# A transformer layer on 8 cores: the row load in four parts, and TensorE waiting for all of them

## What was changed

The rows are loaded in four parts of two tiles (128 KB each), parts 0 and 2 issued by SyncE and parts 1 and 3 by ScalarE, each with a semaphore of its own. VectorE's statistics and ScalarE's normalising wait for their own part. VectorE's early operations are reordered: the marks of the heads come ahead of the statistics, and the operations on the weight column come behind the normalising. TensorE warms up with 12 matmuls where it had 14, and waits for all four parts before the aligned block. VectorE clears three tiles of V where it cleared two, and ScalarE five where it cleared six.

```diff
--- before.py
+++ after.py
@@ -51,6 +51,7 @@
 EPS = 1e-5
 SHIFT_LIMIT = 40.0
 FETCH_BLOCK = 256
+CLEARED_BY_DVE = 3
 LOW_RANK_PARTS = [slice(0, HC // 2), slice(HC // 2, HC)]
 
 
@@ -135,7 +136,7 @@
 W_AT = [17, 25]
 FFN_T_AT = 43
 FFN_H_AT = 45
-WARM_UP = [14, 2, 1, 2]
+WARM_UP = [12, 2, 1, 2]
 
 
 def build(nc, x_in, rot, ent, fast_b, w_fc, w_proj, u_in, v_in, gate, out):
@@ -240,7 +241,7 @@
         projected = sb("projected", [P, QT_TILES, C])
         y = sb("y", [P, OT, C])
 
-        s_x = [sem(f"s_x{i}") for i in range(2)]
+        s_x = [sem(f"s_x{i}") for i in range(len(STEPS))]
         s_wr = sem("s_rot_ent_loaded")
         s_fbu = sem("s_fast_b_and_u_loaded")
         s_lw = sem("s_low_rank_weights_loaded")
@@ -326,13 +327,17 @@
 
 
         def load_rows(engine, i):
-            engine.dma_start(X[:, OT * i:OT * (i + 1), :],
-                             x_in[OWN * i:OWN * (i + 1), :].rearrange("(p t) c -> p t c", p=P)).then_inc(s_x[i], 16)
+
+            half, part = divmod(STEP * i, OT)
+            engine.dma_start(X[:, STEPS[i], :],
+                             x_in[OWN * half:OWN * (half + 1), :].rearrange("(p t) c -> p t c", p=P)[:, part:part + STEP, :]
+                             ).then_inc(s_x[i], 16)
 
 
         @block.sync
         def _(sp):
             load_rows(sp, 0)
+            load_rows(sp, 2)
             for column, src in ((rot_c, rot), (ent_c, ent)):
                 sp.dma_start(column[:, :], src.rearrange("h (d o) -> (h d) o", o=1)).then_inc(s_wr, 16)
             sp.dma_start(fbT[:, :], fast_b.rearrange("a b -> b a"), allow_slow_non_contiguous=True).then_inc(s_fbu, 16)
@@ -433,12 +438,13 @@
         def _(act):
 
             load_rows(act, 1)
+            load_rows(act, 3)
             act.wait_ge(s_zero, 2)
-            nc.scalar.copy(V[:, STEP:, :, :].rearrange("p t h v -> p (t h v)"),
-                           zero[:, :].to_broadcast([P, (TILES - STEP) * H * VW])).then_inc(s_vz, 1)
-
-            act.wait_ge(s_x[0], 16)
+            nc.scalar.copy(V[:, CLEARED_BY_DVE:, :, :].rearrange("p t h v -> p (t h v)"),
+                           zero[:, :].to_broadcast([P, (TILES - CLEARED_BY_DVE) * H * VW])).then_inc(s_vz, 1)
+
             for i, tiles in enumerate(STEPS[:OT // STEP]):
+                act.wait_ge(s_x[i], 16)
                 act.wait_ge(s_stat, i + 1)
                 for t in range(TILES)[tiles]:
                     nc.scalar.activation(XN[:, t, :], X[:, t, :], ACT.Identity, bias=nmr[:, t:t + 1],
@@ -493,6 +499,8 @@
             warm_up(WARM_UP[0], o_bank)
             pe.wait_ge(s_const, 1)
 
+            for loaded in s_x:
+                pe.wait_ge(loaded, 16)
 
 
             pe.addr_align(FETCH_BLOCK, offset=0, max_nops=0)
@@ -772,7 +780,7 @@
             ch = Chain(dve, c_pre)
             nc.vector.memset(warm[:, :], 0.5).then_inc(s_warm, 1)
             nc.vector.memset(QS[:, PARTS + 1:, :], 0.0).then_inc(s_preset, 1)
-            nc.vector.memset(V[:, 0:STEP, :, :].rearrange("p t h v -> p (t h v)"), 0.0).then_inc(s_vz, 1)
+            nc.vector.memset(V[:, 0:CLEARED_BY_DVE, :, :].rearrange("p t h v -> p (t h v)"), 0.0).then_inc(s_vz, 1)
 
 
             measured, aggregated = {}, {}
@@ -829,32 +837,35 @@
                 dve.wait_ge(s_wc, 2)
                 nc.vector.tensor_scalar(head_w[:, :], head_mask[:, :], wabs[:, 0:1], None, ALU.mult).then_inc(s_hw, 1)
 
+            first_heads()
+            other_heads()
             dve.wait_ge(s_x[0], 16)
-            for t in (0, 1, 2):
-                statistics(t)
+            statistics(0)
+            statistics(1)
             aggregates(0)
+            dve.wait_ge(s_x[1], 16)
+            statistics(2)
+            variances(0)
             statistics(3)
-            variances(0)
-            dve.wait_ge(s_x[1], 16)
+            aggregates(1)
+            dve.wait_ge(s_x[2], 16)
             statistics(4)
-            aggregates(1)
+            variances(1)
             statistics(5)
-            variances(1)
-            statistics(6)
             aggregates(2)
             neg_mean(0)
+            dve.wait_ge(s_x[3], 16)
+            statistics(6)
+            variances(2)
             statistics(7)
-            variances(2)
             aggregates(3)
             neg_mean(1)
             variances(3)
-            first_heads()
+            norm(2)
+            norm(3)
             w_column()
-            norm(2)
-            other_heads()
             w_magnitude()
             w_first_heads()
-            norm(3)
             w_by_head()
 
             dve.wait_ge(s_sq, 1)
```

## The computation

```python
# x: 4 x 1024 x 128, 16 heads of 8 channels; w_fc 512 x 128, w_proj 128 x 512
def attention(x, rot, ent):
    v = x.reshape(B, T, 16, 8).transpose(0, 2, 1, 3)
    q, k = v * rot, v * ent
    return softmax(q @ k.T / sqrt(8)) @ v
def bitlinear(x, w):
    scale = clip(mean(abs(w), axis=1), 1e-5)
    return x @ (clip(round(w / scale), -1, 1) * scale).T
def ffn(x):
    h = bitlinear(x, w_fc) + gate * (x @ v.T @ fast_b.T @ u.T)
    return bitlinear(relu(h) ** 2, w_proj)
x = x + attention(layernorm(x), rot, ent)
x = x + ffn(layernorm(x))
```

## The kernel as it stood

| | |
|---|---|
| time, median of 3 runs | 88.14 us (87.95 to 89.15) |
| time of the profiled execution | 88.08 us |
| its span on the slowest core (core 5) | 86.4 us |
| spans of all cores | 85.4 to 86.4 us |
| granted TensorE clock | 1.000 on seven cores, 0.996 on core 5 |
| busy share of TensorE, ScalarE, VectorE, GpSimd | 90%, 82%, 47%, 24% |
| chain that ended last | TensorE 47%, ScalarE 38%, DMA 5%, VectorE 4% |

### One profiled run, no edit

How to read it: one execution, slowest core, us unless ns; L and a number is a source line. 1 busy time by engine, 2 the same in 40 slices (tenths; PEclk the granted TensorE clock), 3 DMA queues, 4 the chain that set the end, 5 groups by cost and what they waited for, 6 DMA issues and landing times.

```text
span 86.4 us, 1719 instructions; the slowest of 8 cores (85.4 to 86.4 us)
## 1 busy us (share of the span) xinstructions
PE 77.3 (90%) x688; PEld 29.8 (35%) x688; DVE 40.7 (47%) x124; ACT 70.9 (82%) x84; POOL 20.5 (24%) x40
## 2 busy tenths in 40 slices
PE   2998894699999989999999998898899989999970
PEld 1332332222323233221331311312255344568960
DVE  4368899999699300004119300020365054548450
ACT  4946714999999999999998999999999999607630
POOL 5919203000556999940000000000000000000030
PEclk9999999999999999999999999999999999999998
DMA  0719000006889697400000000000000000000003
GB/s 0 232 21 261 0 0 11 0 8 72 144 152 169 158 133 198 77 0 4 0 8 0 0 0 0 0 0 0 0 8 0 0 8 0 0 0 0 0 0 121
DMA packets 4138, 3.85 MB, mean 45 GB/s; under 512 B 1424, under 2 KB 2976, under 8 KB 4128
## 3 DMA queue, kind: packets, MB, share of 16 engines
q1 hardware_dynamic: 3984, 3.45, 19.8%
q10 hardware_dynamic: 144, 0.26, 0.9%
HBM read 1.09 MB, written 0.26 MB: 16 GB/s over the span
## 4 chain that ended last, share of the span: by engine, by line
PE 47%; ACT 38%; DMA 5%; DVE 4%; issue 2%; DVEq 0%; ACTq 0%
ACT E L456 36%; PE psum L605 18%; PE psum L522 9%; PE psum L585 7%; DMA X<-in_x 5%; PE psum L657 4%; PE psum L660 4%; ACT XN L444 2%; DVE bn L781 2%; PE psum L635 1%; PE psum L653 1%; DVE XT L861 1%; ACT squares L449 1%; PE psum L621 1%; PE psum L629 1%
## 5 line engine op out<-in xcount | busy, mean ns | idle before, releaser
L456 ACT ACTIVATE E<-psum 128x1024 f32<-128x1024 f32 (+2 forms) x64 | 57.8, 1025 | 0.9 <-PE psum L585 0.4
L605 PE MATMUL psum<-E,V 128*32 128x256 f32 (+1 forms) x376 | 34.0, 464 | 0.0
L585 PE MATMUL psum<-QT,KT 64*128 64x512 bf16 (+1 forms) x128 | 14.7, 327 | 1.7 <-ACT E L456 1.7
L605 PEld LDWEIGHTS psum<-E,V 128*32 128x32 f32 x376 | 9.0, 108 | 14.2 <-issue 8.6
L428 POOL TENSOR_TENSOR y<-projected,X 128x256 f32<-128x256 f32 x1 | 0.7, 724 | 45.3 <-ACT projected L474 45.3
L585 PEld LDWEIGHTS psum<-QT,KT 64*128 64x128 bf16 x128 | 4.3, 94 | 19.7 <-ACT E L456 19.4
L522 PE MATMUL psum<-Q_with_shift,K 32*128 32x512 f32 x56 | 8.0, 639 | 1.4 <-ACT E L456 1.2
L483 PE MATMUL psum<-warm 128*128 128x512 bf16 x19 | 7.5, 556 | 1.5 <-DVE warm L773 1.5
L989 DVE COPY o_sb<-psum 128x256 f32<-128x256 f32 (+1 forms) x3 | 1.5, 513 | 9.0 <-PE psum L605 9.0
L1021 DVE COPY uT<-psum 16x512 f32<-16x512 f32 x1 | 0.7, 679 | 9.9 <-PE psum L629 9.9
L406 POOL COPY V<-XN 128x128 f32<-128x128 f32 (+1 forms) x6 | 2.0, 371 | 12.7 <-DVE QS L910 8.9
(11 more groups left out here) (122 smaller groups left out, 79.0 us busy)
## 6 DMA issues: line engine op xcount, KB each, us to landing
KT<-KS SPq DMA_DIRECT2D x6, 256.0 KB, 4.5
QT<-QS SPq DMA_DIRECT2D x6, 128.0 KB, 3.9
X<-in_x ACTq DMA_DIRECT2D x1, 256.0 KB, 4.4
X<-in_x SPq DMA_DIRECT2D x1, 256.0 KB, 4.2
w_fc<-in_L_ffn_w_fc SPq DMA_DIRECT2D x1, 256.0 KB, 4.2
w_proj<-in_L_ffn_w_proj SPq DMA_DIRECT2D x1, 256.0 KB, 4.4
out<-y SPq DMA_DIRECT2D x2, 128.0 KB, 1.8
u_sb<-in_L_ffn_u SPq DMA_DIRECT2D x1, 32.0 KB, 5.1
```

The costliest lines, as they stand in the source:

```text
L456: nc.scalar.activation(E[:, at:at + banks, :].rearrange("p k n -> p (k n)"), psum[:, HALF * first:HALF * (first + banks)], ACT.Exp, bias=s ...
L585: last = nc.tensor.matmul(bank(unit_bank(n) + bk)[:, width * i:width * (i + 1)], KT[rows, x, P * jt:P * (jt + 1)], QT[rows, x, P * tiles[0 ...
L605: last = nc.tensor.matmul(o_bank[VW * h:VW * (h + 1), columns], V[:, jt, HG * g + h, :], E[:, at, width * i + of_unit.start:width * i + of ...
```

## Measured

New time over old: 0.9885, so faster.

| | before | after |
|---|---|---|
| time, median | 88.42 us (87.95 to 89.15, 6 runs) | 87.38 us (86.84 to 88.05, 6 runs) |
| ratio to before, 95% interval | | 0.9885 (0.9849 to 0.9921) |
| span of the slowest core, profiled execution | 86.4 us | 86.3 us |
| spans of all cores, profiled execution | 85.4 to 86.4 us | 84.9 to 86.3 us |

What follows compares the result with a forecast made beforehand. Until the first scores one dependent chain bounds the kernel, TensorE and ScalarE later, so the chain's gain should reach the end nearly whole. 88.14 - 0.85 (earlier rows) + 0.1 (given back) = 87.4 us, range 86.8 to 88.3.

Steps and rivals of the forecast that it cites:

- The first rows at 4.1 to 4.2 us: Row load at the start: half-size first parts on each queue arrive then, 0.8 to 0.9 us earlier than VectorE's 5.02 us.
- The last parts at 5.0 to 5.4 us, needed only near 7.4 us: Row load's end: last parts land at 5.0 to 5.4 us, long before the fourth variance is needed near 7.4 us.
- The four powers and both normalisings shift together: GpSimd's back-to-back powers (2.69 us) start at the first variance, about 0.85 us earlier; ScalarE's normalising and VectorE's shift equally.
- TensorE's warm-up ends near 6.65 us and is in time: Before the transposes: 12 matmuls end near 6.65 us, first normalised tile comes about 6.75 us, so TensorE should be in time.
- The small column operations and the later issue of the other loads cost 0.1 us: Column operations put behind the normalising and other loads issued 0.4 us later give back some 0.1 us.
- The rival, TensorE's wait delays its instruction fetch and the fetch stalls the transposes: Before the transposes: fetch held until the last part lands, stall over a microsecond beyond the gain, 88.7 us; no separate chance.

## Looking back

### Why the prediction was right

The forecast was 87.4 us, a gain of 0.75 us (0.85 us at the rows, 0.1 us given back). Measured were 87.38 us, a ratio of 0.9885 (0.9849 to 0.9921), which is 1.0 us: right, and somewhat larger than the sum. That the time itself is met to 0.1 us is partly luck: the forecast started from 88.14 us, and the kernel before measured 88.42 us over six executions, 0.28 us more, which the larger gain made up.

**The main cause is the split of the row load.** The head of this kernel is one dependent chain that waits for the first rows, and with four parts of 128 KB the first rows are complete earlier than with two loads of 256 KB. The split put alone into the kernel before took 87.34 us (0.987 of before, 0.978 to 0.996); the change with two loads again took 89.0 us (1.0074, 1.0034 to 1.0114). The first statistics moved from a median of 4.64 us over the cores to 3.67 us (3.68 us with the split alone). What follows the first exponential took 72.3 us before and 72.2 us after on core 5.

**The first rows at 4.1 to 4.2 us: right in direction, the term was too small.** They were worked on at 3.48 to 3.74 us. The forecast took the one core of the page, whose rows came late (5.04 us; the earliest core had 4.02 us), and the part's share of the flow from it. It explained the gain by the smaller part alone, and that is only some of it: on core 5 the first packet of the rows began at 1.79 us where it began at 2.55 us before, 0.76 us of the 1.39 us by which its statistics came earlier; the other 0.6 us are an estimate of what the size did, below the 0.8 to 0.9 us forecast. Before, four cores began their flow at 1.8 us and four at 2.3 to 2.6 us, and the late four were the longest; with four parts all began at 1.8 to 2.1 us. That the late starts go away was not foreseen, so the size of the term owes something to luck. VectorE's clearing and marking last until 3.56 us, so on all eight cores it waits less than 0.2 us for the first part; on two, where the statistics start at 3.48 us and overlap the last marking, it does not wait at all.

**The last parts at 5.0 to 5.4 us, needed only near 7.4 us: this step missed.** The last packets ended at 4.0 to 4.2 us on four cores and at 4.9 to 5.5 us on the other four, and on these VectorE waited for the third part until 5.2 us on two and until 5.6 and 5.7 us on two. And a late third part is not free: VectorE's order puts the fifth tile's statistics, which need it, ahead of the second variance and the first negative means, which do not. On core 3 the part landed at 5.73 us, GpSimd idled 0.76 us between its first and second power, ScalarE idled 1.32 us ahead of its first normalising, TensorE idled 1.30 us, and its granted clock went down to 0.55 in the stretch from 9.5 to 11.9 us; the core started its exponentials at 14.06 us, 0.03 us ahead of the latest core before. The forecast looked at when the fourth variance is wanted and not at what stands behind the wait in VectorE's order. That is part of the reason that the median gain is 0.97 us at the first statistics and 0.75 us at the first exponential (13.70 to 12.95 us). Putting the second variance and the first negative means ahead of that wait was not tried.

**The four powers and both normalisings shift together: right.** On core 5 the powers took 2.69 us before and 2.74 us after, back to back, from 6.20 us and from 4.69 us.

**TensorE's warm-up ends near 6.65 us and is in time: right, for more reason than was given.** Twelve ended at 5.6 to 6.8 us. With 14 in the changed kernel the transposes of core 0 began at 7.00 us, and the time was 87.43 us (0.9897, 0.9864 to 0.9929), which is not told apart from 87.38 us. The squares wait for the fourth tile that ScalarE normalises, so the first transposes have slack.

**The small column operations and the later issue of the other loads cost 0.1 us: they cost nothing that shows.** On core 0 the statistics started 0.93 us earlier (4.41 to 3.48 us) and the bound 0.94 us earlier (10.48 to 9.54 us). A loss of 0.1 us lies behind the bound: from there to the first exponential that core took 2.98 us before, 3.07 us after, and 2.97 us in the changed kernel without TensorE's wait. Which step between the wait and the scores takes this is open; the difference ends in TensorE's issue of the matmul in front of the first exponential (0.85 us of idle against 0.75 us).

**The rival, TensorE's wait delays its instruction fetch and the fetch stalls the transposes: it fell.** Its price did not add up either: a stall of over a microsecond more than was gained would give over 89.1 us, and the 88.7 us that the forecast names are 0.6 us above its 88.14 us. With the wait TensorE's first 16 KB instruction fetch began at 5.7 to 9.2 us, without it at 3.75 to 4.34 us, before the change at 4.2 to 5.1 us. The transposes began at 6.2 us on core 0 both with and without the wait. The opposite rival, that the wait is what helps because it keeps the fetch away from the rows, fell as well: without the wait the kernel took 87.28 us (0.9869, 0.9821 to 0.9917), and the wait with 12 warm-ups alone made the kernel before slower (88.81 us, 1.0044, 1.0006 to 1.0083). The Trainium skill, page Runtime: NRT & Kernel Launch, section Instruction fetch mechanics, says that a sequencer fetches its next block while it executes the current one, mostly hidden; the trace agrees: on core 0 the fetch began at 6.6 us with the wait and at 4.2 us without it, and the median times are 0.1 us apart.

**What was not foreseen: the shorter warm-up is a cost that the earlier rows pay for.** Twelve warm-ups alone in the kernel before took 88.96 us (1.0063, 1.0023 to 1.0103). In its profiled execution TensorE idled 0.9 to 1.8 us ahead of the transposes on the five cores whose rows came late; their mean granted clock was 0.980, and on one of them, looked at by stages, it stood at 0.50 from 9.5 to 11.5 us. A mean clock below 0.985 was found on 38 of 72 core executions, against 5 of 192 with 14 warm-ups and 1 of 48 in the changed kernel. It costs such a core 0.3 to 0.5 us at the first exponential. The Trainium skill, page TensorE: Matmul & The Clock Gate, section Part 1, says that the array's clock has two states, half rate for an idle engine and full rate for a busy one; the trace agrees on the two levels, 0.50 and 1.00. Here 0.50 stood in a stretch in which TensorE was busy throughout, behind the idle time.

**What stays open.** Why the flow of two loads begins at 2.3 us or later on some cores (13 of 32 in the profiled executions) and that of four parts on none of 32 is not settled. Nor is why the last packets of the rows end near 4.1 us on some cores and past 4.9 us on others. On the four late cores one to eight packets of 1 KB took 0.8 to 1.4 us each, where the median is under 0.1 us, and no instruction fetch of the same core lay beside them. The kernel with the split alone, which has no wait, shows such packets on two cores too, so the wait does not make them.

### What to carry to other kernels

When the start of a kernel is a chain that waits for its first data, split that load so that what the first operation needs completes on its own; a gain there reaches the end whole if nothing later depends on the start. When a load is split, walk each engine's order and see which operation, ready without the part, stands behind the wait for it. Judge a warm-up by the core on which the first real work comes latest, not by the earliest or the typical one: here shortening it was free only together with what brings the data earlier. Measure the spare matmuls by what the first consumer waits for, not by when TensorE starts.

### What was unexpected of the hardware

- The eight cores do the same work, yet the same load reached them at 4.02 to 5.04 us, with its first packet at 1.8 us on four cores and at 2.3 to 2.6 us on four. The slowest core sets the time, so one core's rows are not the sum. With four parts the first statistics started at 3.48 to 3.74 us in the changed kernel, but at up to 4.43 us in the other kernels with four parts.
- Idle time of 0.9 to 1.8 us behind a warm-up of 12 matmuls was enough to take the granted clock to 0.50, where the same kernel with idle time of 0.6 us or less kept 1.00. It isn't a plain rule of that gap: over the profiled executions of all eight kernels TensorE idled 0.8 to 2.1 us there on 21 cores, and on 11 of these it kept its clock (the longest gap was 1.64 us) while on 10 it lost it (the shortest was 0.81 us).
